# First block of an eight-block transformer kernel: the order of its three parts and the steps of its key and value units

**Profiler page.** How to read it: one execution, slowest core, us unless ns; L and a number is a source line. 1 busy time by engine, 2 the same in 40 slices (tenths; PEclk the granted TensorE clock), 3 DMA queues, 4 the chain that set the end, 5 groups by cost and what they waited for, 6 DMA issues and landing times. The chain is left out here.

```text
span 1879.6 us, 27841 instructions
## 1 busy us (share of the span) xinstructions
PE 1503.2 (80%) x10272; PEld 1051.0 (56%) x10272; DVE 1072.2 (57%) x2614; ACT 646.5 (34%) x1232; POOL 511.3 (27%) x563
## 2 busy tenths in 40 slices
PE   5677777867899877989799578787994887859994
PEld 4566556764555545555588355555672555654552
DVE  6668866865545556666425576656435766552223
ACT  4445464611111113446224044451411444402331
POOL 7777777400000042220010222100002221004552
PEclk9878997857899887999699689886996899858997
DMA  6455647602000042231300635411126354272225
GB/s 188 118 147 170 183 124 202 166 1 73 1 1 1 0 65 44 44 52 20 118 1 1 117 78 86 78 35 34 41 72 122 76 85 78 76 242 65 81 79 170
DMA packets 146903, 156.66 MB, mean 83 GB/s; under 512 B 17835, under 2 KB 127060, under 8 KB 143572
## 3 DMA queue, kind: packets, MB, share of 16 engines
q1 hardware_dynamic: 113012, 99.56, 23.6%
q0 software_dynamic: 16896, 46.16, 8.4%
q10 hardware_dynamic: 16864, 9.18, 1.6%
HBM read 125.66 MB, written 28.44 MB: 82 GB/s over the span
## 5 line engine op out<-in xcount | busy, mean ns | idle before, releaser
L858 DVE TENSOR_REDUCE a_row_max<-banks 128x2 f32<-128x512 f32 x384 | 246.7, 684 | 135.5 <-PE banks L643 130.0
L1733 POOL DMA_INDIRECT m_rows<-in_L_xattn_rpe,m_idx x258 | 264.5, 1025 | 87.0 <-issue 76.2
L643 PE MATMUL banks<-a_k_stack,a_q_stack 96*128 96x256 bf16 x768 | 160.1, 302 | 69.3 <-DMA a_q_stack<-a_q_parts_dram 58.1
L789 ACT ACTIVATE a_probs<-banks 128x512 f32<-128x512 f32 x256 | 141.2, 598 | 150.0 <-PE banks L669 148.0
L558 POOL MEMSET a_v<- 128x2048 f32 (+1 forms) x3 | 3.8, 1274 | 605.0 <-POOLq L67 605.0
L643 PEld LDWEIGHTS banks<-a_k_stack,a_q_stack 96*128 96x128 bf16 x768 | 65.4, 104 | 152.0 <-DMA a_q_stack<-a_q_parts_dram 61.6
L1845 PE MATMUL banks<-all_ident,m_rows 128*128 128x128 f32 x516 | 80.2, 305 | 50.0 <-DMA m_rows<-in_L_xattn_rpe,m_idx 38.4
L155 PE MATMUL banks<-f_w,f_hT 128*128 128x512 f32 x256 | 113.5, 602 | 0.0
L687 PE MATMUL banks<-a_probs,a_v 128*32 128x256 f32 x1536 | 111.4, 411 | 2.1 <-ACT a_probs L789 1.4
L669 PE MATMUL banks<-a_q_stack,a_k_stack 99*128 99x256 bf16 x512 | 100.9, 285 | 10.3 <-DMA a_q_stack<-a_neg_max_parts 9.8
L1845 PEld LDWEIGHTS banks<-all_ident,m_rows 128*128 128x128 f32 x516 | 66.6, 159 | 62.8 <-DMA m_rows<-in_L_xattn_rpe,m_idx 46.3
(11 more groups left out here) (414 smaller groups left out, 3139.1 us busy)
## 6 DMA issues: line engine op xcount, KB each, us to landing
m_decay<-m_neg_running_max SPq DMA_DIRECT2D x24, 512.0 KB, 6.2
a_k_stack<-a_k_parts_dram SPq DMA_DIRECT2D x96, 128.0 KB, 5.1
a_q_parts_dram<-a_q_parts SPq DMA_DIRECT2D x24, 384.0 KB, 3.0
a_q_stack<-a_q_parts_dram SPq DMA_DIRECT2D x64, 128.0 KB, 5.5
f_w_w<-in_L_ffn_w SPq DMA_DIRECT2D x32, 256.0 KB, 5.6
a_q_stack<-a_q_parts_dram SPq DMA_DIRECT2D x16, 384.0 KB, 7.7
m_rows<-in_L_xattn_rpe,m_idx POOLq DMA_INDIRECT x258
f_w_qkv<-in_L_ffn_Wqkv SPq DMA_DIRECT2D x8, 512.0 KB, 6.5
```

The source lines that it names most:

```text
L643: mm = pe.matmul(ps[:, j * S:(j + 1) * S], Q[b % BUFS][0:ROWS, h + j, t * P:(t + 1) * P], K[b % BUFS][0:ROWS, 0 if shared_kv else h + j, : ...
L789: act.activation(probs[:, h % 8, :, :].rearrange("p m s -> p (m s)"), PS[:, n % RING0, :], ACT.Exp).then_inc(exp_done, 1)
L858: dve.tensor_reduce(MX[:, b % 2, t, h:h + 2], bank(b, ("A", i)).rearrange("p (h m) -> p h m", h=2), AX.X, ALU.max).then_inc(emptied(b, ("A ...
L1733: pool.indirect_dma_start(out=rows[:, i % RING, j, :], out_offset=None, in_=io["L0_xattn_rpe"], in_offset=bass.IndirectOffsetOnAxis(ap=idx ...
```

**Old kernel.**

- median of 3 runs: 1877.35 us (1867.07 to 1878.93)
- profiled execution, its own time: 1881.88 us
- span of its trace: 1879.6 us
- granted TensorE clock, mean: 0.858
- busy: TensorE, VectorE, ScalarE, GpSimd: 1503.2, 1072.2, 646.5, 511.3 us
- gathers of `rpe` (L1733, GpSimd): first and last start: 3.2 and 353.5 us

**Reference program.**

```python
pos_emb = rpe[hops]                                   # hops: 256 x 256 indices, rows of 256 floats
log_D = log_fg_matrix + ig[:, :, None, :]             # -inf above the diagonal
max_log_D = jnp.max(log_D, axis=-1, keepdims=True)
D = jnp.exp(log_D - max_log_D)
pe = pos_emb.reshape(Sq, Sq, NH, DH)
k_hop = jnp.einsum('bhvc,vmhc->bhvm', qh, pe)
qk = jnp.einsum('bhsd,bhtd->bhst', qh, k_scaled)
C = (qk + k_hop) * D
normalizer = jnp.maximum(jnp.abs(jnp.sum(C, axis=-1, keepdims=True)), jnp.exp(-max_log_D))
h = (C / (normalizer + EPS)) @ vh
# ... layer norm per head, scale, bias, residual
```

**Change tried.** The block of whole rows moves from second place to last, so the second diagonal block becomes part 1. QK_AT, PREP_AT, PV_AT and POST_AT are set for this order. The 24 units are put one into each of steps 36 to 59, four keys' units and two values' units in turn, where before the keys lay in steps 24 to 40 and 49 to 52 and the values in 53 to 60. Counters that numbered units of one kind by their place in the list now use NTH. The values' weights get a place of their own, so all weights load at step 24. In the diagonal parts the decay table takes its column term and its cap in one operation per head instead of two operations over all heads.

```diff
-    for part, (tile, keys) in enumerate(((0, 0), (1, 0), (1, 1))):
+    for part, (tile, keys) in enumerate(((0, 0), (1, 1), (1, 0))):
...
-    QK_AT = {**{14 + r: (1, r) for r in range(4)}, **{18 + r: (0, r) for r in range(4)}, **{42 + 2 * r: (2, r) for r in range(4)}}
+    QK_AT = {**{14 + r: (1, r) for r in range(4)}, **{18 + r: (0, r) for r in range(4)}, **{26 + 3 * r: (2, r) for r in range(4)}}
...
-        for part, first in ((0, 19 + 5 * b // 2), (1, 49 + 15 * b // 8)):
+        for part, first in ((0, 19 + 3 * b // 2), (1, 36 + 3 * b)):
             PREP_AT.setdefault(first, []).append((part, b))
             MULT_AT[first + 2] = (part, b)
             PV_AT[first + 4] = (part, b)
             if part == 1:
-                PREP_AT.setdefault(first + 4, []).append((2, b))
-            elif b % 2:
-                POST_AT.update({first + 6 + i: (b - 1, i) for i in range(3)})
+                PREP_AT.setdefault(first + 5, []).append((2, b))
+                if b % 2 == 0:
+                    POST_AT.update({first + 2 + i: (b, i) for i in range(3)})
...
-    UNITS = [(layer, b) for layer in (2, 3) for b in range(B)] + [("v", b) for b in range(B)]
-    UNIT_AT = [24, 26, 29, 31, 33, 34, 35, 36, 37, 38, 39, 40, 49, 50, 51, 52] + list(range(53, 61))
+    UNIT_AT = list(range(36, 60))
+    VALUES_AT = (39, 40, 45, 46, 51, 52, 57, 58)
+    KEYS_AT = [at for at in UNIT_AT if at not in VALUES_AT]
...
-    KEYS, QUERIES = (0, 0, 1), (0, 1, 1)
+    KEYS, QUERIES = (0, 1, 0), (0, 1, 1)
...
             def make_unit(u):
...
-                pe.wait_ge(s["qk_taken"], sum(1 for at in QK_AT if at <= UNIT_AT[u]))
-                if u >= 2:
-                    pe.wait_ge(s["keys_split"], min(u - 1, N_KEYS))
-                if u >= N_KEYS + 2:
-                    pe.wait_ge(s["values_taken"], u - 1 - N_KEYS)
+                if u < 2:
+                    pe.wait_ge(s["qk_taken"], len(QK_AT))
+                else:
+                    pe.wait_ge(s["values_taken" if UNITS[u - 2][0] == "v" else "keys_split"], NTH[u - 2] + 1)
...
             def prepare(part, b):
...
-                of = gT[:, b // 4, KEYS[part], b % 4, 0:MH, None]
-                i = dve.tensor_tensor(t, t, bc(of, [P, MH, P]), ALU.add)
-                if part != 1:
-                    st.step(i)
-                    i = dve.tensor_tensor(t, t, bc(cap[:, None, :], [P, MH, P]), ALU.min)
+                of = gT[:, b // 4, KEYS[part], b % 4, :]
+                if KEYS[part] == QUERIES[part]:
+                    for h in range(MH):
+                        i = dve.scalar_tensor_tensor(t[:, h, :], t[:, h, :], of[:, h:h + 1], cap[:, :], ALU.add, ALU.min)
+                else:
+                    i = dve.tensor_tensor(t, t, bc(of[:, 0:MH, None], [P, MH, P]), ALU.add)
```

More of the change, by code:

```diff
@@ L1619, in phase_mlstm @@
     QKS = [QK_AT[s] for s in range(STEPS) if s in QK_AT]
-    UNITS = [(layer, b) for layer in (2, 3) for b in range(B)] + [("v", b) for b in range(B)]
-    UNIT_AT = [24, 26, 29, 31, 33, 34, 35, 36, 37, 38, 39, 40, 49, 50, 51, 52] + list(range(53, 61))
-    N_KEYS = 2 * B
+    UNIT_AT = list(range(36, 60))
+    VALUES_AT = (39, 40, 45, 46, 51, 52, 57, 58)
+    KEYS_AT = [at for at in UNIT_AT if at not in VALUES_AT]
+    UNITS = [("v", VALUES_AT.index(at)) if at in VALUES_AT else (2 + KEYS_AT.index(at) // B, KEYS_AT.index(at) % B) for at in UNIT_AT]
+    NTH = [sum(1 for other in UNITS[:u] if (other[0] == "v") == (UNITS[u][0] == "v")) for u in range(len(UNITS))]
     TABLES, VALUES = 3, 2
-    KEYS, QUERIES = (0, 0, 1), (0, 1, 1)
+    KEYS, QUERIES = (0, 1, 0), (0, 1, 1)
     SCALE = float(MHD) ** -0.5
@@ L1647, in phase_mlstm @@
         first_half = qT[:, :, :].rearrange("p k (b t v) -> p k b t v", b=B, t=TT)[:, :, :, 0, :]
-        unit_w = {2: first_half[:, 1, 0:4, :].rearrange("p (k n) v -> p k n v", k=KD), 3: first_half[:, 1, 4:8, :].rearrange("p (k n) v -> p k n v", k=KD)}
-        unit_w["v"] = unit_w[2]
+        unit_w = {layer: [first_half[:, 1, at + k * KD:at + (k + 1) * KD, :] for k in range(KD)] for layer, at in ((2, 0), (3, 4))}
+        unit_w["v"] = [first_half[:, 0, 0:KD, :], wg[:, 0:4, :, :].rearrange("p n g e -> p (n g e)").rearrange("p (n v) -> p n v", v=P)]
         parts = [first_half[:, 0, 2:8, :].bitcast(BF16).rearrange("p (s k) l -> p s k l", s=3),
@@ L1792, in qk @@
                     pe.wait_ge(s["qk_taken"], n)
-                units = sum(1 for at in UNIT_AT if at < QK_STEP[n])
-                if units:
-                    pe.wait_ge(s["keys_split"], units)
                 before = sum(1 for at in PV_AT if at < QK_STEP[n])
@@ L1832, in make_unit @@
                         if which == "v":
-                            mm = pe.matmul(ps[:, n, :].rearrange("p (a v) -> p a v", a=2), CT[:, k, b * S + n * P:b * S + (n + 1) * P], w[:, k, :, :],
+                            mm = pe.matmul(ps[:, n, :].rearrange("p (a v) -> p a v", a=2), CT[:, k, b * S + n * P:b * S + (n + 1) * P], w[k],
                                            start=(k == 0), stop=(k == KD - 1))
                         else:
-                            mm = pe.matmul(ps[:, n, :], w[:, k, n, :], CT[:, k, b * S:(b + 1) * S], start=(k == 0), stop=(k == KD - 1))
+                            mm = pe.matmul(ps[:, n, :], w[k][:, n, :], CT[:, k, b * S:(b + 1) * S], start=(k == 0), stop=(k == KD - 1))
                 mm.then_inc(s["unit_done"], 1)
@@ L1981, in load_unit_weights @@
                 for k in range(KD):
-                    act.dma_start(unit_w[which][:, k], src[:, k]).then_inc(unit_w_loaded[which], 16)
+                    act.dma_start(unit_w[which][k], src[:, k]).then_inc(unit_w_loaded[which], 16)
             def first_part(u):
@@ L1994, in second_part @@
             def second_part(u):
-                act.wait_ge(s["rest_ready"], u + 1)
+                act.wait_ge(s["rest_ready"], NTH[u] + 1)
                 act.activation(parts[u % 2][:, 1, :, :], unit_bank(u), ACT.Copy).then_inc(s["part1_ready"], 1)
@@ L1999, in store_keys @@
                 layer, b = UNITS[u]
-                act.wait_ge(s["keys_split"], u + 1)
+                act.wait_ge(s["keys_split"], NTH[u] + 1)
                 act.dma_start(keys[layer][b].rearrange("s (k p) l -> p s k l", p=P), parts[u % 2]).then_inc(unit_stored[u % 2], 16)
@@ L2009, in store_values @@
                 b = UNITS[u][1]
-                act.wait_ge(s["values_taken"], u - N_KEYS + 1)
+                act.wait_ge(s["values_taken"], NTH[u] + 1)
                 act.dma_start(values_of_3[:, b * TT:(b + 1) * TT, :].rearrange("p t (a v) -> p t a v", a=2), v_out[u % 2]).then_inc(unit_stored[u % 2], 16)
@@ L2030, in _ @@
                     u = UNIT_AT.index(i - 1)
-                    if u < N_KEYS:
+                    if UNITS[u][0] == "v":
+                        store_values(u)
+                    else:
                         second_part(u)
-                    else:
-                        store_values(u)
-                if i - 2 in UNIT_AT and UNIT_AT.index(i - 2) < N_KEYS:
+                if i - 2 in KEYS_AT:
                     store_keys(UNIT_AT.index(i - 2))
@@ L2040, in _ @@
                     take_ctx(b)
-                if i == UNIT_AT[0] - 2:
+                if i == 24:
                     act.wait_ge(s["qk_taken"], sum(1 for at in QK_AT if at < i))
[L2043 to L2046, removed]
+                    for which in (2, 3, "v"):
+                        load_unit_weights(which)
                 if i == LOG_AT:
@@ L2060, in _ @@
                     u = UNIT_AT.index(i)
-                    if u < N_KEYS:
+                    if UNITS[u][0] == "v":
+                        take_values(u)
+                    else:
                         first_part(u)
-                    else:
-                        take_values(u)
             for b in range(B):
@@ L2190, in rest_of @@
             def rest_of(u):
-                dve.wait_ge(s["part0_ready"], u + 1)
+                dve.wait_ge(s["part0_ready"], NTH[u] + 1)
                 for k in range(KD):
@@ L2197, in third_part @@
             def third_part(u):
-                dve.wait_ge(s["part1_ready"], u + 1)
+                dve.wait_ge(s["part1_ready"], NTH[u] + 1)
                 dve.tensor_tensor(parts[u % 2][:, 2, :, :], unit_bank(u), parts[u % 2][:, 1, :, :], ALU.subtract).then_inc(s["keys_split"], 1)
@@ L2239, in _ @@
                     take(i - 2)
-                if i - 1 in UNIT_AT and UNIT_AT.index(i - 1) < N_KEYS:
+                if i - 1 in KEYS_AT:
                     third_part(UNIT_AT.index(i - 1))
@@ L2282, in _ @@
                         dve.sem_inc(s["post_done"], 1)
-                if i in UNIT_AT and UNIT_AT.index(i) < N_KEYS:
+                if i in KEYS_AT:
                     rest_of(UNIT_AT.index(i))
```

**Outcome.** About level: a run takes 0.36% less time than it did.

| | before | after |
|---|---|---|
| median of 17 runs each | 1871.56 us (1865.67 to 1879.51) | 1865.81 us (1861.0 to 1869.79) |
| ratio | | 0.9964, 95% interval 0.9949 to 0.9978 |
| span of the profiled execution | 1879.6 us | 1867.0 us |
| last gather starts | 353.52 us | 362.82 us |
| weighing of the last part starts | 378.76 us | 371.84 us |

The kernel is faster by 0.36%, some 6 us. Both traces agree with that in the first block: it ends 6.9 us earlier. The other 5.7 us between the two spans lie in later blocks, whose code is the same: there they took 1450.5 and 1444.8 us, and 1442.4 us in a second trace of the kernel after, so they differ by as much without any change.

What follows compares the result with a forecast made beforehand. Bound by gather issue on GpSimd: about 7 us from waits plus 10 to 11 us from a shorter lag make 17 to 18 us, with perhaps 1 to 2 us more from the last tables; predicted 1859 us, range 1847 to 1871.

Steps and rivals of the forecast that it cites:

- The tail only starts earlier: Behind the block's last slot: weighing the last part, sums and normalisation are the same work and just start earlier.
- The lag behind the last gather shrinks from 17 to 6 or 7 us, worth 10 to 11: At the block's end, the last slot's multiplication follows the last gather by 6 or 7 us, not 17.
- the term behind it: At the block's end, preparation of the last tables also ends earlier, worth perhaps another 1 to 2 us.
- The gathers lose their waits and end 7 us earlier: On GpSimd, gathers lose the 8.7 us of waiting for TensorE, less an unavoidable part, so about 7 us.
- the light slots: Steps with two units of rows instead of four, put last so that the backlog moves while the work stays the same.
- keep pace, nearly: Steps 36 to 59 hold the gathers' pace, about 5 us per step of four; a ring of four slots absorbs passing lag.
- The risk named, VectorE falling behind in those steps: Steps 36 to 59: VectorE lags about 1.5 us per step, gathers end 30 us later, 1890 us; chance of slower 0.04.
- the pace hold until about 320 us: In the kernel before, gather issue sets the pace until about 320 us; then the last diagonal block stalls gathers, 4.46 us at 331 us.

Runs made afterwards that it cites:

- the five altered kernels: The change plus: third staging buffer; products moved apart; weights' loads spread; finishing left out; third buffer and finishing left out. Ratios 0.9942, 0.9971, 0.9971, 0.9929, 0.9935.
- one kernel that kept the finishing: The kernel after, with the third part's query-key products moved from steps 26, 29, 32, 35 to 25, 28, 31, 34: 1867.4 us, ratio 0.9971.

**Why the block gained 7 us where 17 to 18 were forecast.**

The forecast was 1859 us, with a range from 1847 to 1871 and about even chances of more or less than 1%. The measured 1865.81 us is in the range and faster, and under 1%. That it lies so near is in part luck: the forecast took about 18 us off a median of 1877.35 us from three runs, and over 17 runs the same kernel has 1871.56 us, 5.8 us less. The change itself gained 5.8 us between the medians and 6.9 us in the traces of the first block, about a third of what was forecast.

In what follows a slot is a set of up to four gathers that go through the engines together, and the weighing is VectorE multiplying the last part's scores with their decay tables, the first work that needs every slot. The forecast was a sum: the gathers of table rows on GpSimd set the pace and end about 7 us earlier; the last slot's product follows 10 to 11 us closer behind them; the last decay tables give another 1 to 2 us; and the tail behind is the same work. The trace after has 9.3 us later, 11.3 us closer and 4.9 us behind the product in place of these, which makes the 6.9 us.

**The tail only starts earlier: right.** From the weighing of the last part to the next block's first load it takes 50.35 us before and 50.38 us after. All that is won there is won by its start, 378.76 to 371.84 us, 6.9 us.

**The lag behind the last gather shrinks from 17 to 6 or 7 us, worth 10 to 11: right, and the term behind it too small.** Up to the last slot's product the lag went from 17.1 to 5.8 us (353.52 to 370.59 us before, 362.82 to 368.58 us after), 11.3 us less. From that product to the weighing it went from 8.2 to 3.3 us, 4.9 us less where 1 to 2 were forecast: in the kernel before, the last decay tables stood on VectorE between the last slots' additions. Counted from the end of the last gather to the weighing it is 24.3 us before and 8.0 us after. A second trace of the kernel after has 10.8 us, with the granted clock at 0.56 and not 1.00 from 355 to 360 us, and the weighing at 372.38 us.

**The gathers lose their waits and end 7 us earlier: wrong, and the step that failed.** They end 9.3 us later (7.1 us in the second trace). The forecast took a gather as 1.25 us, from the median duration of 0.95 us and 0.30 us of issue, and saw only the 8.7 us of waiting for TensorE to be won. But the gathers before had durations of up to 2.97 us, and what they take above 0.95 us each makes 19.4 us, more than all the waiting. With the change it makes 23.2 us, and the waiting 15.4 us (7.5 us in the second trace). The ground was lost in the middle and not won back at the end.

In the middle, gathers 88 to 128 (counted from 0) took 51.7 us before, 58.8 and 58.7 us in two traces after, and 59.2 to 62.7 us in the five altered kernels. The gather instructions themselves account for it: 8.7 us above 0.95 us each in place of 1.6. A long gather nearly always started while VectorE worked on two tensors in SBUF, and ended about 0.8 us after that work. The change puts the first part's eight decay tables and weightings on VectorE every one or two steps and not every two or three, and the second diagonal block has its queries laid out every two slots and not every four, so more gathers meet such work. That VectorE is the cause is read from these coincidences; no run changed its work in this stretch. In the later steps, where the finishing of the first half of the queries was left out, the gathers' durations fell too (from 8.7 to 5.9 us above 0.95 us each), which fits, but one kernel that kept the finishing had 6.1. With the weights' loads spread over three steps gathers 88 to 128 still took 59.2 us, so that burst is not the cause. Gathers 128 to 152 lost another 3.1 us (0.8 us in the second trace) waiting for TensorE, which took the query-key products and a weighted sum in the same steps; with the products moved to other steps that stretch took 32.8 us, as before.

At the end, in steps 36 to 59, the light slots gave nothing back. The forecast had them keep pace, nearly; they took 5.92 us each where four gathers take 5.0, the ring of four slots ran full, and gathers 152 to 257 took 147.6 us, as long as before (147.2). ScalarE, which copies each slot's rows, stood 52.0 us (23.4 before) for the stores of key units: with one unit in every step and two staging buffers, a buffer is needed again in the step in which its store is issued, and one such store held it for 7.4 us. With a third staging buffer alone those waits fell to 6.9 us, a step to 5.18 us, gathers 152 to 257 to 140.2 us, and the weighing began at 363.52 us, 8.3 us earlier. With the finishing of the first half left out, which takes work from VectorE and leaves ScalarE's waits at 55.8 us, the gathers took 140.8 us and it began at 363.82 us. With both, 137.2 us and 361.74 us. So ScalarE's waits and VectorE's work lie in one chain of slots that together exceeds the gathers' pace: the third buffer took the gathers' waiting there from 7.7 to 0.5 us, and leaving the finishing out took it to 3.7 us. What is left, 5.5 us even with both, is in the longer gathers. TensorE's granted clock over slots 36 to 59 was 0.91 with the change and 0.96 with the third buffer; what share that has in the shorter steps stays open.

**The risk named, VectorE falling behind in those steps: half right.** VectorE's load is part of it, but the forecast did not look at the stores, though the trace of the kernel before already had ScalarE waiting 23.4 us for them where units lay in consecutive steps. It also put the trouble too late: it had the pace hold until about 320 us and the last diagonal block come then, but that block's slots began at 270.3 us, and 2.67 of the 8.7 us of waiting came at 241.6 us, in the rows below the diagonal.

The main cause of the measured outcome is thus the lag of 24.3 us between the last gather and the weighing, cut to 8.0 us, less the 9.3 us by which the gathers end later. That the lag shrank because the last slots are light and stand without units is read from the two traces; no run put the units back there. In whole times the third buffer gives 1861.11 us, ratio to the kernel before 0.9942 (0.992 to 0.9963), beside 0.9964 (0.9949 to 0.9978) for the change: the intervals overlap, so its 8.3 us are shown in the block's trace and not beyond doubt in the time. How the gathers' delay divides differs between two traces of the change (waits for TensorE 15.4 and 7.5 us), and the worth of spreading the weights' loads stays open: with them spread the weighing began at 367.99 us in one trace, with no gain in time (ratio 0.9971, 0.9957 to 0.9985).

**What to carry to other kernels.**

When units of work move to one per step, work out for each buffer how long its store is under way against the steps until it is needed again: here two buffers, each needed again within a step, and a store that held one for 7.4 us did not fit steps of 5 us. When order is changed under an engine that paces the rest, its cost per item need not be constant: look at the sum of its durations and not only at the median, and at which of its neighbour's operations lie beside it in the new order. And a lag at the end is to be counted up to the first instruction that every later one waits for, not to the last one of the engine one happens to follow.

**What the runs showed of the hardware.**

The length of a gather on GpSimd depended on what VectorE was doing when it started. In the kernel after, of 54 gathers that start while VectorE runs a two-tensor operation with an operand in a bank of PSUM none is over 1.03 us; of 92 that start during a two-tensor operation with both in SBUF (64 elements or more in each partition) 58 are, by up to 1.87 us (2.82 us in all), and most of the others start in the last 0.22 us of it. In the kernel before it is none of 48, and 52 of 87. The Trainium skill, "SBUF — State Buffer", section "Who interferes with whom", says that an operation of VectorE with two SBUF inputs contends with a GpSimd instruction that reads SBUF, and that whichever comes second waits for the whole of the first; the 0.82 us behind VectorE's end in all three gathers shown agree with that. The same section of the Trainium skill adds that a probe did not see `tensor_tensor` stall a DMA; the gathers here, which take their indices from SBUF, were stalled by it.
